# The first group's q and k loaded during the projection, and the experts' loads on SyncE's queue

## The edit

There are three parts. First, `q_aug` and `k_aug` are given their place ahead of the projection, whose buffers are put in an order such that the first half of `q_aug` lies over `w_f` and half of `xt`, and the first half of `k_aug` over `xn` and half of `xT`. SyncE issues the four loads of q for the first group in the projection's chunk 6 and the four of k in chunk 7, each behind the stores of the second tile of the chunk, and the block ends only when they have landed. At the start of attention only the steps' rows and v are loaded. Second, in the experts' stage W_o and the first two chunks of y are loaded from SyncE's queue, W_o ahead of the bias; and TensorE turns the first two tiles of rows as soon as their buffers are free, and waits for the last low part of the weights only ahead of the first product. Third, `combine` splits y in four instructions of 128x512 per chunk on ScalarE and on VectorE where there was one of 128x2048, and TensorE waits for each quarter.

```diff
--- before.py
+++ after.py
@@ -242,13 +242,15 @@
         m.slot_cell = sb("slot_cell", [P, NT], I32)
         m.gate = sb("gate", [P, NT], F32)
         m.tile_expert = sb("tile_expert", [1, SLOT_TILES + 1], I32)
+        with nc.sbuf_tensor("q_aug", [P, 2, HG, S], F32R) as m.q_aug:
+            with nc.sbuf_tensor("k_aug", [P, 2, HG, S], F32R) as m.k_aug:
+                pass
         project_and_route(nc, m)
         with ExitStack() as c:
 
             with nc.sbuf_tensor("w_nat", [P, 2, E, KC, D], F32) as m.w_nat:
                 pass
-            m.q_aug = c.enter_context(nc.sbuf_tensor("q_aug", [P, 2, HG, S], F32R))
-            m.k_aug = c.enter_context(nc.sbuf_tensor("k_aug", [P, 2, HG, S], F32R))
+            c.enter_context(nc.sbuf_tensor("aug_space", [P, 2, 2, HG, S], F32R))
             attend(nc, m)
 
             right = lambda n, s, d: held.enter_context(nc.sbuf_tensor(n, s, d, side="right"))
@@ -278,16 +280,17 @@
         sb = lambda n, s, d: c.enter_context(nc.sbuf_tensor(n, s, d))
         pb = lambda n, s, d: c.enter_context(nc.psum_tensor(n, s, d))
         sem = lambda n: c.enter_context(nc.semaphore(n))
+        q_early, k_early = m.q_aug[:, 0], m.k_aug[:, 0]
         w_f = sb("w_f", [P, KC, 3 * D], F32)
+        xt = sb("xt", [P, 2, TPC, D], F32)
         w_hi = sb("w_hi", [P, KC, 3 * D], F32R)
+        xn = sb("xn", [P, 2, TPC, D], F32)
+        xT = sb("xT", [P, 2, 2, KC, CH], F32R)
+        xT_hi, xT_lo = xT[:, :, 0], xT[:, :, 1]
         w_lo = sb("w_lo", [P, KC, 3 * D], F32R)
         wg_f = sb("wg_f", [P, KC, E], F32)
         wg_parts = sb("wg_parts", [P, KC, P], F32R)
         logT = sb("logT", [2 * E, N], F32)
-        xt = sb("xt", [P, 2, TPC, D], F32)
-        xn = sb("xn", [P, 2, TPC, D], F32)
-        xT_hi = sb("xT_hi", [P, 2, KC, CH], F32R)
-        xT_lo = sb("xT_lo", [P, 2, KC, CH], F32R)
         st_hi = sb("st_hi", [P, BANKS, CH], F32R)
         st_lo = sb("st_lo", [P, BANKS, CH], F32R)
         st_v = sb("st_v", [P, 2, D], F32)
@@ -370,6 +373,7 @@
         w_hi_done, w_lo_done, wg_done = sem("w_hi_done"), sem("w_lo_done"), sem("wg_done")
         blank, ident_done, cols_set, cols_loaded, filled, tables = (
             sem("blank"), sem("ident_done"), sem("cols_set"), sem("cols_loaded"), sem("filled"), sem("tables"))
+        q_preloaded, k_preloaded = sem("q_preloaded"), sem("k_preloaded")
         step_made = sem("step_made")
         rows_stored, zeros_stored, alibi_stored = sem("rows_stored"), sem("zeros_stored"), sem("alibi_stored")
         made, logits_ready, shifted, exp_done, step_done, hot_ready, counted = (
@@ -405,6 +409,31 @@
                     if t == 0:
                         sp.dma_start(xt[:, 1], x_c[1]).then_inc(x_loaded[1], 16)
 
+                first_keys = slice(0, S)
+
+                def preload(aug, sources, rows_d, loaded):
+                    for part, d in enumerate(sources):
+                        sp.dma_start(aug[part * DH:(part + 1) * DH, :, first_keys].bitcast(F32),
+                                     d[0].rearrange("(h d) n -> d h n", d=DH)[:, :, first_keys]).then_inc(loaded, 16)
+                    sp.dma_start(aug[ROW_ALIBI:ROWS, :, first_keys].bitcast(F32), rows_d[:, :, first_keys]).then_inc(loaded, 16)
+
+                def preload_queries():
+
+                    sp.wait_ge(w_lo_done, THIRDS)
+                    for t in (*hi_stored, *lo_stored):
+                        sp.wait_ge(t, 16 * (NCH // 2) * NQK // BANKS)
+                    sp.wait_ge(rows_stored, 16 * (5 + 2 * QC * QC))
+                    sp.wait_ge(alibi_stored, 32 * QC)
+                    preload(q_early, (m.q_hi_d, m.q_hi_d, m.q_lo_d), m.q_rows_d, q_preloaded)
+
+                def preload_keys():
+
+                    sp.wait_ge(xn_stored[0], 16 * NCH // 2)
+                    sp.wait_ge(xn_stored[1], 16 * NCH // 2)
+                    sp.wait_ge(transposed, NCH * KC)
+                    sp.wait_ge(group_done, (NCH - 1) * NG)
+                    preload(k_early, (m.k_hi_d, m.k_lo_d, m.k_hi_d), m.k_rows_d[:, 0:HG], k_preloaded)
+
                 def body(i, half, more):
                     ch = 2 * i + half
                     batch, cc = i // (QC // 2), (i % (QC // 2)) * 2 + half
@@ -420,6 +449,11 @@
                         sp.dma_start(hi_d[g, :, bass.ts(cc, CH)], st_hi[:, e % BANKS].bitcast(F32)).then_inc(hi_stored[e % BANKS], 16)
                         sp.wait_ge(lo_done, ch * NQK + e + 1)
                         sp.dma_start(lo_d[g, :, bass.ts(cc, CH)], st_lo[:, e % BANKS].bitcast(F32)).then_inc(lo_stored[e % BANKS], 16)
+                        if isinstance(i, int) and i == NCH // 2 - 1 and e == 1:
+                            if half == 0:
+                                preload_queries()
+                            else:
+                                preload_keys()
                     for a in range(TPC):
                         sp.wait_ge(copied, ch * NG + NQK + a + 1)
                         sp.dma_start(v_c[ch * TPC + a], st_v[:, a % 2]).then_inc(v_stored[a % 2], 16)
@@ -431,6 +465,8 @@
                     sp.wait_ge(s, 16 * NCH * TPC // 2)
                 for s in xn_stored:
                     sp.wait_ge(s, 16 * NCH // 2)
+                for s in (q_preloaded, k_preloaded):
+                    sp.wait_ge(s, 16 * 4)
 
             @block.gpsimd
             def _(pool):
@@ -835,7 +871,7 @@
 
         aug_loaded = [sem("aug_loaded0"), sem("aug_loaded1")]
 
-        first_loaded = [sem(f"first_loaded{cc}") for cc in range(QC - 1)]
+        first_loaded = [sem("first_steps_loaded")]
         v_loaded = [sem("v_loaded0"), sem("v_loaded1")]
         max_rows_loaded = [sem("max_rows_loaded0"), sem("max_rows_loaded1")]
         y_stored = [sem("y_stored0"), sem("y_stored1")]
@@ -850,7 +886,7 @@
         cleared = sem("cleared")
         token_made, tokens_stored = sem("token_made"), sem("tokens_stored")
         AUG = 16 * 8
-        FIRST_AUG = AUG, AUG + 16 * 2 * QC
+        FIRST_AUG = 0, AUG + 16 * 2 * QC
         STEP_ROWS = 16 * 2
         EARLY_PARTS, LATE_PARTS = (0, 1), (2,)
         steps_loaded = sem("steps_loaded")
@@ -904,17 +940,13 @@
                     wait_past(sp, pv_done, (g - 1) * NR)
                     if isinstance(g, int) and g == 0:
 
-                        for cc in range(QC - 1):
-                            load_qk(g, half, slice(cc * CH, (cc + 1) * CH), first_loaded[cc])
-                            if cc == 0:
-                                load_steps(half, slice(0, CH), first_loaded[0])
+                        load_steps(half, slice(0, CH), first_loaded[0])
                     else:
                         load_qk(g, half, slice(0, S), aug_loaded[half])
                     gb = g % GB
                     v_bg = m.v_d.rearrange("(b j p) (g e) -> b g p j e", b=B, p=P, e=P)
                     sp.dma_start(v_sb[:, half], v_bg[g // GB, gb]).then_inc(v_loaded[half], 16)
                     if isinstance(g, int) and g == 0:
-                        load_qk(g, half, slice(S - CH, S), aug_loaded[half])
                         load_steps(half, slice(CH, S), steps_loaded)
 
                 def max_rows(g, cc, half):
@@ -1189,11 +1221,6 @@
                         if (dg, kind, n) == (1, UNIT, 0):
 
                             pe.wait_ge(aug_loaded[1 - half], FIRST_AUG[1 - half] + AUG * ((g + 1) // 2))
-                        if isinstance(g, int) and g == 0 and (dg, kind, n) == (0, UNIT, OF_CHUNK[1][0]):
-                            pe.wait_ge(first_loaded[1], AUG)
-                        if isinstance(g, int) and g == 0 and (dg, kind, n) == (0, UNIT, OF_CHUNK[QC - 1][0]):
-
-                            pe.wait_ge(aug_loaded[0], FIRST_AUG[0])
                         bank, earlier = banks[dg, kind, n]
                         bank_free(earlier, g, taken)
                         if kind == UNIT:
@@ -1263,7 +1290,7 @@
 
                 def step(g, half, first, last):
                     if first:
-                        pe.wait_ge(first_loaded[2], AUG)
+                        pe.wait_ge(first_loaded[0], STEP_ROWS)
                     pe.wait_ge(v_loaded[half], 16 * (g // 2 + 1))
                     exps, adds = base(pe, g, NSU), base(pe, g, ADDS)
                     taken = base(pe, g, NMU), None if last else base(pe, g + 1, NMU)
@@ -1286,7 +1313,6 @@
                                 row_sums(g, r, exps, adds)
                             value_products(g, half, r, exps)
 
-                pe.wait_ge(first_loaded[0], AUG + STEP_ROWS)
                 events = [e for e in PLAN_BEFORE[0] if e[1] in (UNIT, TURN)]
                 maxima(events, BANKS_BEFORE, 0, 0, (0, None))
                 groups(pe, step)
@@ -1343,13 +1369,20 @@
 
             @block.sync
             def _(sp):
+                sp.dma_start(m.yT[:, 0], m.w_o.rearrange("(k p) n -> p k n", p=P)).then_inc(wo_loaded, 16)
                 sp.dma_start(bias_all[:], m.b_e.partition_broadcast(P)).then_inc(b_loaded, 16)
```

(34 more changed lines are left out.)

## What the kernel has to compute

```python
xn = (x - mean(x)) / sqrt(var(x) + 1e-5)                  # per token
q, k, v = split(xn @ W_qkv)                               # W_qkv (512, 1536)
attn = q @ k.T / sqrt(32) + alibi_bias + causal_mask      # per batch and head
y = softmax(attn) @ v
expert = argmax(softmax(xn @ wg))                         # one of 8 for each token
ffn = gate * (xn @ W[expert].T + b[expert])               # W (8, 512, 512)
out = x + y @ W_o + ffn
```

## The kernel as it stood

| | |
|---|---|
| median of 3 runs | 1722.48 us (1721.84 to 1725.93) |
| the profiled execution | 1722.8 us, span 1721.1 us |
| TensorE (PE) busy | 1620.0 us, 94% of the span |
| VectorE (DVE) busy | 1044.1 us, 61% |
| ScalarE (ACT) busy | 748.9 us, 44% |
| GpSimd (POOL) busy | 873.2 us, 51% |
| mean granted TensorE clock | 0.971 of full |
| TensorE's longest wait, start of attention | 19.5 us for a load of q and k |
| TensorE's wait for the experts' turned weights | 4.1 us for the last low part |
| TensorE's wait inside the experts' tiles | 7.3 us for gathered rows |
| TensorE's wait at the start of combine | 7.6 us for the low part of y |

### One profiled run, no edit

One profiled execution on the slowest core, in us unless ns is written; L12 is line 12 of the kernel. 1 busy time (PEld: TensorE's weight loads), 2 busy tenths in 40 slices (PEclk: granted clock), 3 DMA queues, 4 the chain that ended last, 5 costly groups with the idle time before them and its releaser, 6 DMA issues. The chain is left out here.

```text
span 1721.1 us, 26967 instructions
## 1 busy us (share of the span) xinstructions
PE 1620.0 (94%) x9266; PEld 990.0 (58%) x9267; DVE 1044.1 (61%) x2451; ACT 748.9 (44%) x1574; POOL 873.2 (51%) x869
## 2 busy tenths in 40 slices
PE   5999999589999999999999999999999997799898
PEld 4888888445445545555554545544554433588686
DVE  6443432487787777776777767766777601544466
ACT  3222222114555555565665655654655564411110
POOL 5500000006895874874874874875775685232350
PEclk9999999768999999999999999999999999899899
DMA  7655654697505504604603703702802301455695
GB/s 244 219 196 184 202 197 163 154 159 135 68 8 109 97 9 92 109 14 85 116 14 78 123 8 73 133 8 62 145 8 72 144 7 60 137 161 167 204 394 220
DMA packets 99244, 205.68 MB, mean 120 GB/s; under 512 B 11164, under 2 KB 28604, under 8 KB 93484
## 3 DMA queue, kind: packets, MB, share of 16 engines
q1 hardware_dynamic: 85208, 172.26, 39.5%
q0 software_dynamic: 9248, 23.53, 4.3%
q10 hardware_dynamic: 4672, 8.41, 1.7%
HBM read 124.55 MB, written 79.07 MB: 118 GB/s over the span
## 5 line engine op out<-in xcount | busy, mean ns | idle before, releaser
L1143 ACT ACTIVATE probs_sb<-score_ps 128x512 f32<-128x512 f32 (+3 forms) x1280 | 585.4, 550 | 459.0 <-PE score_ps L1215 440.1
L1045 DVE TENSOR_REDUCE part_max<-max_ps 128x1 f32<-128x512 f32 x768 | 473.7, 680 | 214.0 <-PE max_ps L1183 213.7
L1183 PE MATMUL max_ps<-k_aug,q_aug 104*128 104x512 f32 (+3 forms) x1280 | 509.6, 410 | 36.8 <-DMA k_aug<-steps_d 19.5
L1215 PE MATMUL score_ps<-q_aug,k_aug 106*128 106x512 f32 (+4 forms) x1280 | 479.5, 397 | 12.7 <-ACT probs_sb L1143 7.3
L992 POOL TENSOR_TENSOR quad_sum<-probs_sb 128x512 f32<-128x512 f32 x288 | 359.8, 1282 | 164.5 <-ACT probs_sb L1143 143.3
L1183 PEld LDWEIGHTS max_ps<-k_aug,q_aug 104*128 104x128 f32 x1280 | 247.5, 194 | 223.5 <-DVE part_max L1045 85.8
L1215 PEld LDWEIGHTS score_ps<-q_aug,k_aug 106*128 106x128 f32 (+1 forms) x1280 | 241.3, 190 | 149.1 <-ACT probs_sb L1143 123.3
L1259 PE MATMUL acc_ps<-probs_sb,v_sb 128*32 128x512 f32 (+3 forms) x2560 | 287.8, 535 | 0.0
L1041 DVE CUSTOM_DVE_ANT_0 max_ps<-max_ps,mask_row 128x384 f32<-128x384 f32 (+3 forms) x512 | 239.2, 515 | 53.8 <-PE max_ps L1183 50.7
L999 POOL TENSOR_TENSOR quad_sum<-quad_sum,probs_sb 128x512 f32<-128x512 f32 x192 | 239.2, 1285 | 0.2
L1008 POOL TENSOR_SCALAR_AFFINE_SELECT probs_sb<-probs_sb 128x512 f32<-128x512 f32 x128 | 80.5, 638 | 191.1 <-ACT probs_sb L1143 190.5
(11 more groups left out here) (177 smaller groups left out, 1750.6 us busy)
## 6 DMA issues: line engine op xcount, KB each, us to landing
k_aug<-k_hi_d SPq DMA_DIRECT2D x14, 1024.0 KB
q_aug<-q_hi_d SPq DMA_DIRECT2D x14, 1024.0 KB
slot_y_d<-y_rows SPq DMA_DIRECT2D x39, 256.0 KB, 2.0
xn_d<-xn SPq DMA_DIRECT2D x8, 1024.0 KB, 5.5
q_hi_d<-st_hi SPq DMA_DIRECT2D x32, 256.0 KB, 3.5
q_lo_d<-st_lo SPq DMA_DIRECT2D x32, 256.0 KB, 3.8
k_hi_d<-st_hi SPq DMA_DIRECT2D x32, 256.0 KB, 2.5
k_lo_d<-st_lo SPq DMA_DIRECT2D x32, 256.0 KB, 2.8
```

Of the source, the lines that this page charges most:

```text
L1045: nc.vector.tensor_reduce(part_max[:, hh * QT + i, kc:kc + 1], max_ps[:, bank, 0:w], AX.X, ALU.max).then_inc(max_taken, 1)
L1143: nc.scalar.activation(probs[:, r % P_SLOTS, hh, off:CH], score_ps[:, (r * HG + hh) % S_BANKS, off:CH], ACT.Exp).then_inc(exp_done, 1)
L1183: nc.tensor.matmul(max_ps[:, bank, 0:w], q_aug[0:ROW_MAX, half, hh, i * P:(i + 1) * P], k_aug[0:ROW_MAX, half, hh, kc * CH:kc * CH + w], s ...
L1215: nc.tensor.matmul(score_ps[:, u % S_BANKS, off:CH], k_aug[rows, half, hh, jb * P:(jb + 1) * P], q_aug[rows, half, hh, cc * CH + off:(cc + ...
```

## Forecast, written ahead of the run

TensorE, busy for 94% of the span, was taken as the bound, so only ending its long waits pays. Net 11 us from the preloads, 10 from the experts and 3 from combine sum to 24 us: 1699 us, range 1690 to 1711.

## On the chip

New time over old: 0.9834, so faster.

The changed kernel takes 1695.84 us (median of four runs, 1691.02 to 1700.62), the kernel before 1724.2 us (1721.84 to 1728.06). The ratio is 0.9834 with a 95% interval of 0.9806 to 0.9861: 28 us faster. The profiled execution has a span of 1692.3 us.

The account below looks back on a forecast made before the run.

Parts of the forecast that it names:

- The first wait of attention: Start of attention: TensorE idles 19.5 us; 12 us of its first wait and all 2.7 us of its second go, 15 us.
- The late end of the projection: Chunk 7: 3.3 MB of k ahead of the stores take 16 us at 206 GB/s; block ends about 4 us later.
- 15 - 4: Preloads: 15 us gained at the start of attention, about 4 us lost at the projection block's end, net 11 us.
- The experts' stage: Experts' first tiles: 7 us from the earlier gather, 1 for the slow clock, 2 of the weights' low-part wait: 10 us.
- Combine: Combine's first product waits for whole pieces on ScalarE (1.9 us) and VectorE (2.2 us); quarters save about 3 us.
- The way to the other side: Projection: preloads move far more slowly among the stores, both chunks stall, block ends 28 us late: 1723 us, no gain.

## Review

### Why the prediction was right in sum and wrong in two of its terms

The change was forecast at 1699 us (1690 to 1711), 24 us faster; it took 1695.8 us, 28 us faster. The main cause is that TensorE no longer waits for data at three places where it stood idle: with the preloads alone the kernel took 1708.4 us, and with the experts' and combine's parts alone 1713.4 us, against 1723.7 us before. The misses of the parts partly cancel, which is luck: the first wait gave 4.2 us more than forecast and the projection's late end cost 5.3 us more, and 6.4 us came that the forecast did not have. Point by point:

**The first wait of attention: right, and bigger.** The forecast took 12 us off the first wait, on the estimate that the small loads left at the block's start would land in 4 us, and 2.7 us off the second. In fact the first maxima matmul does not read what those loads bring and runs 0.03 us after the block begins (332.73 against 332.70), so the whole 16.2 us from first issue to first matmul went, and the 2.7 us wait too (2.4 us of lead up to the first score matmul). I had put the steps' rows in front of the maxima because the kernel before waited for them together with the rest; the diff moves that wait behind the maxima, to the first scores.

**The late end of the projection: the right mechanism in part, sized at 4 us, measured at 9.3.** The forecast let 3.3 MB of k pass at 206 GB/s, in 16 us, in front of chunk 7's stores, with 4 us of delay at the block's end. The three large parts of k do start their packets within 16.4 us (296.3 to 312.7), and for 14 of them no packet of a store starts. What the 16 us missed is the last piece, 320 KB of extra rows of k for 10 partitions: it goes as ten packets of 32 KB that take 3.8 to 4.4 us each and end at 316.7, and from 313 to 315 us the DMA engines are busy to 0.37 and move 133 GB/s. The store issued 1.8 us after the first load of k landed 21.5 us after its issue, at 318.2. ScalarE waits 13.7 us for it, its copy comes at 318.34 instead of 306.96, VectorE starts the slots at 320.73 instead of 310.99, and the block ends 8.3 us later than before, or 9.3 from the lead of 1.0 us that the trace had ahead of the preloads. Had the transfer taken the 16 us of the forecast, the copy would have come some 4 us earlier, and the block with it; that is an estimate from these times (316.7 against 296.3 + 16), and no run leaves the extra rows out.

Of the 9.3 us, 8.2 arose in chunk 7; without the preload of k the block began at 325.8 instead of 332.7. The 1.1 us of chunk 6, where the forecast had none, is within what traces of the same code differ: two other kernels with the same projection code up to there, with the preloads alone and with only q preloaded, lose 0.1 and 2.6 us in it. The forecast, and my first theory after it, laid the delay on the order in SyncE's queue. That was wrong in the main: with all preloads on GpSimd's queue the stores still took 16.6 us, the first attention matmul ran at 332.9 us and the kernel took 1694.3 us. The DMA engines that the queues share are the cause.

**What the forecast did not have: 6.4 us in attention's first scores.** Before, a score matmul waited 4.0 us for rows of maxima, 16 KB that stood behind the last loads of the first group on busy DMA engines (share 1.00 from 370 to 380 us). With the loads of q and k moved ahead the engines are idle from 350 to 360 us (share 0.01) and the wait is gone. With only q preloaded a wait of the same kind, 3.7 us long, stood at the first score matmul, and the kernel took 1702.8 us. The other 2.4 us lie where the granted clock was 0.81 to 0.85 before and 0.93 to 1.00 after. That is the net miss: the start was worth 15.6 us at the last score matmul where the forecast had 11; 15 - 4 was really 16.2 + 2.4 - 9.3 + 6.4 = 15.7.

**The experts' stage: right.** 10 us were forecast, in 7 for the gather, 1 for the clock and 2 for the weights' last low part. Measured: TensorE gains 1.5 us up to the first product of a tile, where the wait of 4.1 us for the weights' last low part became one of 3.6 us for the rows' low part, and 8.7 us from there to the last product, 10.2 us. Of the 8.7, 7.3 are the wait for gathered rows; the rest lies where the granted clock was 0.84 before (1500 to 1510 us) and is 1.00 after (from 1474 us on). With the experts' and combine's parts alone the 8.7 us came again. GpSimd's 10.8 us wait for W_o's low part held up the gather of tile 4; with the load of y on SyncE's queue the gathers follow each other and the 7.3 us wait is gone. W_o's low part still takes VectorE 2.3 us, and TensorE waits only 0.2 us for what comes behind it.

**Combine: right.** Splitting y in quarters was forecast at 3 us; 2.8 were measured (4.29 us from ScalarE's first instruction to the first matmul, now 1.42).

**The way to the other side did not come.** It needed a block that ends 28 us late; it ended 8.3 us late, less than a third of that.

### What to carry to other kernels

A load moved ahead into a busy stage is not free when the DMA engines have slack on average: ask how long the stores whose buffers the stage needs back will stand still, at the rate of that very load. Here it was the whole length of the load, down to its last small piece: 320 KB in ten packets that took 4 us. Moving the load to another engine's queue changed who issued it, not what it collided with. Sending its parts from two queues into both halves of the partitions raised its rate from 206 to 258 GB/s, for 2 us at this place and no gain in time that could be told from noise. Look behind the first wait, too: here the small transfers after it (16 KB of maxima) had been waiting for the same loads, and were worth 4 us more.

### What the runs showed of the hardware

The rate of a transfer went with the partitions that it covered in SBUF: 84 ns for a 2 KB packet across 128 partitions (24.4 GB/s on each of 16 engines), 168 ns for one into 32 partitions (12.2), 658 ns for an 8 KB packet into 32 partitions (12.4), and 322 ns for 2 KB into 16 partitions (6.4). I had expected the long lines of 8 KB to pass faster than the 2 KB lines of before; they did not.

The Trainium skill gives a reason in "SBUF — State Buffer", section "Door 1: The DMA port swizzle (why `[64,N]` ≈ `[32,N]`)": partitions 0 to 63 are reached through only 8 of 16 DMA ports and 64 to 127 through the other 8, with 189 GB/s measured and about 218 GB/s at the limit for 32 partitions. This case's trace agrees: 16 x 12.4 = 199 GB/s.

The same page says, in the section "Can I just issue two DMAs to hit both halves?", that two DMAs at once, one at partition 0 and one at partition 64, gave only 6% more than one, as they serialize. The run that sent partitions 0 to 63 and 64 to 105 from two queues measured more: 258 GB/s from 299 to 305 us against 206 in the change, 25% more, and 15.7 GB/s on each engine instead of 12.4. Here the measurement decides; it is far from a doubling, and no run shows why.

A store of 256 KB that landed in 3.0 us alone took 20.9 us beside a preload of 3.3 MB on its own queue and 16.6 us beside one on another queue. A DMA share of 1.0 did not mean the same rate everywhere: with share 1.04 the engines moved 197 GB/s into 32 partitions, and with share 0.91 they moved 350 GB/s from 318 to 323 us, when the stores ran.

Ten packets of 32 KB, the extra rows for 10 partitions, took 3.8 to 4.4 us each, all at the same time; while they ran the DMA engines as a whole were busy to 0.37 (313 to 315 us), and stores issued 15 us before them had still not landed.
